# First chunk's queries and keys projected one sequence at a time, and the second head group's stack sent in two halves

**Trace summary.** How to read it: one execution, slowest core, us unless ns; L and a number is a source line. 1 busy time by engine, 2 the same in 40 slices (tenths; PEclk the granted TensorE clock), 3 DMA queues, 4 the chain that set the end, 5 groups by cost and what they waited for, 6 DMA issues and landing times.

```text
span 237.7 us, 5815 instructions
## 1 busy us (share of the span) xinstructions
PE 226.5 (95%) x1830; PEld 166.9 (70%) x1830; DVE 191.1 (80%) x791; ACT 165.1 (69%) x333; POOL 182.1 (77%) x334
## 2 busy tenths in 40 slices
PE   7998999999999999999998999999999999999994
PEld 7775657666667675666675766677788887787872
DVE  3699897998999889999799988288756796966753
ACT  5448767789687899687975696776667559555560
POOL 6489898999898989898999979256477564666551
PEclk9999999999999999999999999999999999999999
DMA  5717914741008712017624620033324330036201
GB/s 140 224 37 181 295 61 113 201 111 69 4 0 187 199 59 48 1 22 189 170 87 137 206 98 3 0 91 133 101 86 130 123 100 0 0 132 199 95 24 44
DMA packets 16303, 24.38 MB, mean 103 GB/s; under 512 B 3281, under 2 KB 5969, under 8 KB 16145
## 3 DMA queue, kind: packets, MB, share of 16 engines
q1 hardware_dynamic: 15840, 24.01, 35.0%
q10 hardware_dynamic: 432, 0.01, 0.1%
HBM read 13.39 MB, written 1.18 MB: 61 GB/s over the span
## 4 chain that ended last, share of the span: by engine, by line
PE 68%; DVE 17%; ACT 8%; issue 3%; DMA 1%; SPq 1%; DVEq 0%; ACTq 0%
PE bank L933 68%; DVE sc L728 7%; ACT pr L413 3%; ACT h_t L355 2%; ACT xn L368 1%; DMA qk_st<-qk 1%; DVE mx L728 1%; DVE sc L897 1%; DVE qk L643 1%; DVE h_lo L676 1%; DVE qk_st L825 1%; DVE ex L689 1%; DVE stats L631 1%; DVE struck L701 1%; ACT L592 1%
## 5 line engine op out<-in xcount | busy, mean ns | idle before, releaser
L299 POOL TENSOR_SCALAR sc<-sc,mx 128x256 f32<-128x256 f32 x256 | 121.9, 492 | 8.4 <-DVE mx L728 7.1
L728 DVE CUSTOM_DVE_ANT_0 sc<-bank,decay 128x256 f32<-128x256 f32 x256 | 91.1, 420 | 10.5 <-PE bank L933 10.4
L413 ACT ACTIVATE pr<-bank 128x512 f32<-128x512 f32 x128 | 69.4, 596 | 20.7 <-PE bank L933 20.7
L933 PE MATMUL bank<-id_f,sc 128*128 128x128 f32 x512 | 69.3, 277 | 2.6 <-ACT pr L413 2.1
L343 POOL TENSOR_TENSOR act_lo<-sc,act_hi 128x512 fp32r<-128x512 f32 x35 | 45.2, 1295 | 34.6 <-ACT act_hi L583 34.6
L933 PEld LDWEIGHTS bank<-id_f,sc 128*128 128x128 f32 x512 | 55.7, 141 | 16.6 <-issue 8.1
L891 DVE TENSOR_TENSOR pr<-bank,cwb 128x512 f32<-128x512 f32 x32 | 22.1, 689 | 15.5 <-PE bank L933 15.5
L933 PE MATMUL bank<-pr,v_one 128*32 128x256 f32 x512 | 34.3, 385 | 0.0
L592 ACT ACTIVATE bank<-bank 128x512 f32<-128x512 f32 x32 | 18.7, 583 | 20.3 <-PE bank L933 20.0
L897 DVE TENSOR_TENSOR sc<-pr,bank 128x512 f32<-128x512 f32 x36 | 24.8, 688 | 5.7 <-PE bank L933 2.4
L933 PE MATMUL bank<-h_hi,wgu_hi 128*128 128x512 f32 x72 | 28.8, 400 | 0.0
(11 more groups left out here) (112 smaller groups left out, 270.4 us busy)
## 6 DMA issues: line engine op xcount, KB each, us to landing
cwb<-cw_dram SPq DMA_DIRECT2D x64, 128.0 KB, 2.9
qk_st<-qk SPq DMA_DIRECT2D x60, 128.0 KB, 2.7
wgu_sb<-in_w_gu SPq DMA_DIRECT2D x1, 1152.0 KB, 5.4
wgu_sb<-in_x_t SPq DMA_DIRECT2D x4, 256.0 KB, 4.0
x_all<-in_x SPq DMA_DIRECT2D x1, 768.0 KB, 7.6
o_sum<-o_t SPq DMA_DIRECT2D x6, 128.0 KB, 2.1
o_val<-o_t SPq DMA_DIRECT2D x6, 128.0 KB, 2.1
out_dram<-wgu_sb SPq DMA_DIRECT2D x3, 256.0 KB, 3.1
```

The costliest lines, as they stand in the source:

```text
L299: last = nc.gpsimd.tensor_scalar(sc[:, n % RING, t, :], sc[:, n % RING, t, :], -1.0, mx[:, n % RING, t:t + 1], ALU.mult, ALU.add)
L413: nc.scalar.activation(pr[:, n % RING, :, :].rearrange("p a b -> p (a b)"), turn_bank(i, n)[:], ACT.Exp, scale=-1.0).then_inc(s["exp_done" ...
L728: last = nc.vector.tensor_tensor_reduce(sc[:, n % RING, t, :], ps_s[n % SB][:, t * SEQ:t * SEQ + SEQ], decay[:, t, :], float(HD) ** -0.5, ...
L933: return nc.tensor.matmul(o, l, r, start=start, stop=stop, skip_group_check=not check, is_transpose=transpose or None)
```

**Starting point.**

| what | value |
|---|---|
| time, median of 3 runs | 239.13 us (238.85 to 239.4) |
| profiled execution, its own time | 239.48 us |
| its span in the profile | 237.7 us |
| TensorE busy (matmul) | 226.5 us, 95% |
| VectorE busy | 191.1 us, 80% |
| GpSimd busy | 182.1 us, 77% |
| ScalarE busy | 165.1 us, 69% |
| transfers `qk` to `qk_st` | 60 of 128 KB, 2.7 us to landing |
| chain that ended last | TensorE 68%, VectorE 17%, ScalarE 8% |

**Computes.**

```python
mod = (silu(c) @ Wmod).reshape(8, 6, 1, -1)
sa, ca, ga, sb, cb, gb = (mod[:, i] for i in range(6))      # ga, gb kept at least 0.25 from zero
h = layernorm(x) * (1 + ca) + sa
q, k, v = h @ Wq.T + bq, h @ Wk.T + bk, h @ Wv.T + bv        # 16 heads of 8
scores = einsum('bqhd,bkhd->bhqk', q, k) * 8 ** -0.5
scores = scores * exp(-alpha * abs(i - j))
x = x + ga * ((softmax(scores) @ v) @ Wo.T + bo)
h = layernorm(x) * (1 + cb) + sb
probs = softmax(h @ Wr); top_p, top_i = top_k(probs, 2)
x = x + gb * (sum over experts of top_p * (silu(h @ Wg) * (h @ Wu)) @ Wd + shared expert)
```

**Change tried.** In the first chunk queries and keys are projected in two halves of 256 columns. The first sequence's half comes ahead of the second sequence's `first`, in place of three warming matmuls, in the two banks that the first sequence's `first` used; the second's follows when the other two banks are free. Each half is evicted (high part on ScalarE, low part on VectorE) by itself. The second head group's stack goes out as eight transfers of half the columns, the first sequence's four with a semaphore of their own, which the third quad waits for. On VectorE the modulation's evictions move behind the second quad's four heads, and on TensorE the modulation and the value projection move behind the first half of the first quad's transposes.

```diff
-        def stack_slot(eng, g, slot):
+        def stack_slot(eng, g, slot, cols=slice(0, CHUNK), done=None):
             bq, bk = SLOT_BLOCKS[slot]
-            eng.dma_start(qk_st[slot:P:SLOTS, :, g, :].bitcast(F32),
-                          qk[32 * g:32 * g + 32, bq:bk + 1:bk - bq, :].bitcast(F32)).then_inc(s_st[g], 16)
+            eng.dma_start(qk_st[slot:P:SLOTS, :, g, cols].bitcast(F32),
+                          qk[32 * g:32 * g + 32, bq:bk + 1:bk - bq, cols].bitcast(F32)).then_inc(done or s_st[g], 16)
...
+                if g > 1:
+                    for slot in range(SLOTS):
+                        stack_slot(sp, g, slot)
+                    return
+                for slot, (done, count) in ((0, ("qa_hi", 2)), (2, ("qa_lo", 1)), (1, ("qa_lo", 2)), (3, ("qa_lo", 2))):
+                    sp.wait_ge(s[done], count)
+                    stack_slot(sp, g, slot, seq_cols(0), s_sta)
                 for slot, (done, count) in ((0, ("qk_hi_ok", 2)), (2, ("qk_lo_ok", 1)),
                                             (1, ("qk_lo_ok", 2)), (3, ("qk_lo_ok", 2))):
-                    if g == 1:
-                        sp.wait_ge(s[done], count)
-                    stack_slot(sp, g, slot)
+                    sp.wait_ge(s[done], count)
+                    stack_slot(sp, g, slot, seq_cols(1))
...
+            def qk_hi_seq(b, ready, done):
+                for i in range(2):
+                    act_e.wait_ge(s[ready], i + 1)
+                    nc.scalar.activation(qk[:, (Q_HI, K_HI)[i], seq_cols(b)], ps_first[2 * b + i][:, 0:SEQ], ACT.Identity,
+                                         bias=vec_sb[:, (B_Q, B_K)[i]:(B_Q, B_K)[i] + 1], scale=1.0).then_inc(s[done], 1)
...
             h_first(1, "lnt_done", "h_ok")
+            qk_hi_seq(0, "qa_mm", "qa_hi")
             first_hi(1)
-            qk_hi_of(0, 0, ps_t[0])
-            qk_hi_of(0, 1, ps_t[1])
+            qk_hi_seq(1, "qk_mm", "qk_hi_ok")
...
+            def qk_lo_seq(b, ready, done):
+                for i in range(2):
+                    dve.wait_ge(s[ready], i + 1)
+                    bias = vec_sb[:, (B_Q, B_K)[i]:(B_Q, B_K)[i] + 1]
+                    nc.vector.scalar_tensor_tensor(qk[:, (Q_LO, K_LO)[i], seq_cols(b)], ps_first[2 * b + i][:, 0:SEQ], bias,
+                                                   qk[:, (Q_HI, K_HI)[i], seq_cols(b)].bitcast(F32), ALU.add,
+                                                   ALU.subtract).then_inc(s[done], 1)
...
             first_lo(1, 0)
             first_lo(1, 1)
-            head(0, 3)
-            qk_lo_of(0, 0, ps_t[0])
-            qk_lo_of(0, 1, ps_t[1])
+            head(0, QUAD - 1)
+            qk_lo_seq(0, "qa_hi", "qa_lo")
+            qk_lo_seq(1, "qk_hi_ok", "qk_lo_ok")
+            for n in range(QUAD, 2 * QUAD):
+                head(0, n)
             dve.wait_ge(s["bo_mm"], 1)
             dve.wait_ge(s["modb_mm"], 1)
...
-            for n in range(QUAD, 2 * QUAD):
-                head(0, n)
             dve.wait_ge(s["nmr_ok"], 1)
...
                 if i == 0 and g == 0:
                     pe.wait_ge(s["first_ok"], 2 * b + 2)
+                elif i == 0 and g == 1:
+                    pe.wait_ge((s_sta, s_st[g])[b], STACK)
...
                         if i == 0 and q == 1:
+                            pe.wait_ge(s["qa_lo"], 2)
+                        turn(i, q - 1, 0)
+                        if i == 0 and q == 1:
+                            pe.wait_ge(s["qk_lo_ok"], 2)
                             modulate_rest()
                             project_v(0, ps_m)
-                            pe.wait_ge(s["qk_lo_ok"], 2)
-                        turn(i, q - 1, 0)
...
+            def project_seq(b, done):
+                for i in range(2):
+                    mm(ps_first[2 * b + i][:, 0:SEQ], wa_sb[:, (W_Q, W_K)[i], :], h_t[:, seq_cols(b)]).then_inc(s[done], 1)
...
             lnt_first(1, "xn_ok", "lnt_done")
-            warm(3, ps_m)
+            pe.wait_ge(s["ld_attn"], 32)
+            pe.wait_ge(s["first_ok"], 2)
+            project_seq(0, "qa_mm")
             pe.wait_ge(s["h_ok"], 1)
             first(1, 0)
             first(1, 1)
-            pe.wait_ge(s["ld_attn"], 32)
-            project(0, 0, ps_t[0])
-            project(0, 1, ps_t[1])
             pe.wait_ge(s["first_ok"], 4)
-            mm(ps_o[:, 0:1], wa_sb[:, W_O, :], vec_sb[:, B_V:B_V + 1]).then_inc(s["bo_mm"], 1)
+            project_seq(1, "qk_mm")
```

More of the change, by code:

```diff
@@ L128, in build @@
             "stats_a mv_a vare_a rstd_a xn_a lnt_a h_a warm_ok first_mm first_hi first_ok bo_mm bo_ok gate_a gate_b gate_c gate_ok gabo_ok vone_ok pool_init eps_init lg_init whi_ok wlo_ok "
-            "stats_ok mv_ok vare_ok rstd_ok nmean_ok nmr_ok xn_ok lnt_done h_ok qk_mm qk_hi_ok qk_lo_ok v_mm v_ok "
+            "stats_ok mv_ok vare_ok rstd_ok nmean_ok nmr_ok xn_ok lnt_done h_ok qa_mm qa_hi qa_lo qk_mm qk_hi_ok qk_lo_ok v_mm v_ok "
             "s_done ttr_done nd_done t_done exp_done pv_done ot_ok c_done rs_ok token_ok ln_ok rec_ok norm_ok "
@@ L136, in build @@
         s_st = [sem(f"stacked{g}") for g in range(NG)]
+        s_sta = sem("stacked_first")
         s_cwb = [sem(f"cwb_in{u}") for u in range(ROUTED)]
@@ L841, in _ @@
             dve.wait_ge(s["decay_raw"], 1)
-            head(0, 0)
-            head(0, 1)
-            head(0, 2)
+            for n in range(QUAD - 1):
+                head(0, n)
             first_lo(1, 0)
             first_lo(1, 1)
-            head(0, 3)
-            qk_lo_of(0, 0, ps_t[0])
-            qk_lo_of(0, 1, ps_t[1])
+            head(0, QUAD - 1)
+            qk_lo_seq(0, "qa_hi", "qa_lo")
+            qk_lo_seq(1, "qk_hi_ok", "qk_lo_ok")
+            for n in range(QUAD, 2 * QUAD):
+                head(0, n)
             dve.wait_ge(s["bo_mm"], 1)
@@ L1129, in modulate_rest @@
             def modulate_rest():
+                mm(ps_o[:, 0:1], wa_sb[:, W_O, :], vec_sb[:, B_V:B_V + 1]).then_inc(s["bo_mm"], 1)
                 pe.wait_ge(s["ld_mod_b"], 16)
```

**Forecast.** VectorE, not the stack, was taken to bound the third quad's heads: 0.40 + 0.28 - 0.36 - 0.16 = 0.16 us later, handed on to the end, so 239.3 us against 239.13 before, range 238.4 to 240.2.

**After the run.** Change in run time: -0.39%.

The changed kernel is faster: 238.43 us against 239.44 us, medians of 22 runs each; the ratio is 0.9961, with a 95% interval of 0.9944 to 0.9978, or 0.93 us less (0.5 to 1.3). The forecast was 0.16 us more.

What follows compares the result with a forecast made beforehand.

Steps and rivals of the forecast that it cites:

- 0.28 us for ScalarE: First chunk: two new 256-column evictions fill 1.02 us from 11.50, so the first quads' two start 0.28 us later, VectorE's subtractions too.
- 0.40 us for four narrow subtractions in place of two wide: On VectorE, first chunk: four narrow subtractions of 0.47 us replace two wide of 0.74, adding 0.40 us.
- 0.36 us of idle ahead of the modulation, and 0.16 ahead of the heads, taken off: On VectorE up to the third quad's heads: idle of 0.36 us and 0.16 us goes, as modulation moves behind the heads.
- VectorE, and not the stack, decides when the heads run: Third quad: VectorE sets when its heads can run; they began at 20.77 us after only 0.16 us idle.
- The stack at best 0.1 to 0.4 us sooner, since its low parts are no sooner ready: First sequence's half stack: last two transfers need low parts, near 15.8 us against 15.92; lands at best 0.1 to 0.4 sooner.
- What the third quad gains or loses is handed on to the end: After the third quad: GpSimd waits for VectorE (1.15 us at 26.51), so the delay passes on; no later event recovers it.
- The strongest way to the other side: Stack early, VectorE's delays fall into idle, TensorE's whole 0.74 us wait comes off: 238.4 us; faster by over 0.2%: chance 0.24.

**Why the prediction was wrong.**

The forecast was 239.3 us, 0.16 us above the kernel before, from a sum of delays on VectorE up to the third quad's heads. Measured were 238.43 us, 0.93 us below it (0.5 to 1.3). The step that failed is that sum: two of its terms were too large, 0.68 us together where 0.11 was measured, and with the measured ones it gives a gain of half a microsecond. For the heads to make use of that, the stack's scores had to come as much sooner, for which the forecast allowed 0.1 to 0.4 us at best; they came 0.56 sooner.

**The main cause.** The third quad can start when two things are there: its half of the stack, and VectorE. The change brings both forward by about half a microsecond, and either alone stays hidden, wholly or for the most part, behind the other. Counted from the first quad's scores, its heads start at 10.29 us instead of 10.82. With the new order of work on VectorE and TensorE alone they started at 10.88, waiting 0.68 us for scores that waited for the stack; with the halved stack alone, at 10.63, with VectorE busy up to them; with both, and both sequences still projected at once, at 10.24. The lead is 0.53 us there, 0.59 at the fifth quad and 0.56 near 56 us, which lies within the interval of the measured gain.

**What the projection by sequence is for.** Not for the third quad: the new order and the halved stack gave its whole gain. Halving adds four transfers to a queue that issues one each 0.65 us, and the second chunk's first eviction, in which ScalarE writes its queries over those of the first, has to wait until the last of them is done. With order and halves alone that eviction slipped from 17.87 to 18.56 us, the scores near 56 us came at 46.66, later than the 46.46 of before, and the ratio was 0.9991. Projected by sequence, the first transfer is issued at 11.95 us instead of 15.16 (2.35 and 5.21 after the first scores), the queue ends sooner (its sixteenth transfer has its turn 14.86 us after the first scores instead of 15.52), and the eviction runs at 17.74. When the second chunk was given a buffer of its own, so that the eviction needed no transfer, the projection at once did as well: scores near 56 us at 46.00, ratio 0.9966.

**Step by step.** The sum was 0.40 + 0.28 - 0.36 - 0.16 = 0.16 us.

- *0.28 us for ScalarE: measured 0.* The two new evictions were taken to fill 1.02 us from 11.50 us on, the busy time of another pair, and so to push the next pair back from 12.29. (Even so the sum gives 12.52, or 0.23 us.) They fill 0.78 us in the chain (from 11.15 to 11.93) and fit into an idle stretch of 0.79; the next pair starts 2.34 us after the first scores in both kernels (12.29 - 9.95 and 11.94 - 9.60).
- *0.40 us for four narrow subtractions in place of two wide: measured 0.11.* From the first of them to VectorE's next work it is 15.65 - 14.07 = 1.58 us after; before, 16.27 - 14.44 less 0.36 us idle, or 1.47. The 0.47 us each came from a pair that followed ScalarE's evictions one by one. Four in a row fill 1.66 us, at 0.47 to 0.48 us each, so the next starts some 0.08 us ahead of the recorded end of the one before it. The Trainium skill's page Perfetto Trace Analysis (Per-engine timelines) says of VectorE and ScalarE that the recorded window runs to the acknowledged write, while the next instruction may begin to prefetch when execution is done; the overlap of 0.08 us in this trace agrees.
- *0.36 us of idle ahead of the modulation, and 0.16 ahead of the heads, taken off: right,* the second somewhat short. From the statistics to the heads VectorE took 1.45 us before (19.32 to 20.77) and 1.19 after, 0.26 less: the 0.16 shown as idle, and about 0.08 by which instructions run back to back overlap in the record. With the measured terms the sum is 0.11 - 0.36 - 0.26 = -0.51 us; the heads moved by -0.53.
- *VectorE, and not the stack, decides when the heads run: wrong.* Before, VectorE stood 0.16 us ahead of the heads for the scores, and TensorE 0.74 us ahead of the scores for the stack: the stack ended last. After, VectorE runs into the heads without idle. Both had to come forward.
- *The stack at best 0.1 to 0.4 us sooner, since its low parts are no sooner ready: wrong, 0.56.* The low parts did not set it. Before, SyncE issued the four transfers from 15.16 us on, behind the second high part, and the fourth had its turn at 17.29, when its data had lain ready since 15.93; it took 2.9 us to land. After, it has its turn at 15.91, 1.03 us sooner as counted from the first scores, but took 3.4 us, so 0.56 are left. With the new order and the halved stack alone it had its turn no sooner than before (7.36 and 7.34 us after the first scores), and landed 0.7 us sooner, as its 64 KB took 2.2 us. So in the new order the smaller transfers were enough for the third quad without the earlier turn (with the halved stack alone the fourth took 2.7 us; why is not shown).
- *What the third quad gains or loses is handed on to the end: right,* only with the other sign.

The strongest way to the other side, in which the stack lands early and the 0.74 us of TensorE's wait come off for 238.4 us, named the side that came and the mechanism in part. That 238.43 was measured is luck in the number: the wait fell to 0.32 us, not to zero, and the lead that the traces show at the third quad is 0.53 us.

Not settled: at the end the lead, counted from the first scores, is 0.8 us (226.9 against 227.7), 0.56 of it there near 56 us. The rest cannot be put down to the change: from those scores to the end the kernel before took 181.3 us, and the changed kernel 181.0 in one profile and 180.8 in the other, while the kernel with the halved stack alone, whose time did not fall, took 180.7. Nor is it known why the new order alone, with no lead near 56 us, measured 0.55 us below the kernel before (0.1 to 1.0).

**What to carry to other kernels.**

Where a stage waits for two things, list what ends each before costing either: a gain on one alone shows as new idle on the other, as the 0.68 us on VectorE did here with the new order alone. Cutting a transfer in two costs turns in the queue that issues it, so look up who waits for the last transfer of that queue, not only for the first; here that waiter took back the whole gain until it had a buffer of its own or the queue an earlier start. Size short instructions from a row of the same kind run back to back, and not from a pair that was paced by another engine.

**What was not expected of the hardware.**

- Issuing takes its own time: SyncE needed 0.65 us from one transfer to the next, so before the four of a stack took it 2.7 us (15.16 to 17.90), as long as one of 128 KB took to land (2.7 us, median), and the fourth stood 1.36 us with its data ready. The Trainium skill's page DMA: Bandwidth & Descriptors (Issuing engines are not separate DMA queues) calls the time to initiate a transfer usually small relative to the transfer; here it was a quarter of it for one of 128 KB, and as much as one landing for four in a row, and the measurement decides.
- Half the bytes are not half the time: the eight transfers of 64 KB took 2.2 us to land (median) and those of 128 KB 2.7, with single ones of either size from 2.1 to 3.4 us in the changed kernel. Its fourth took 3.4 us in one profile and 3.2 in the other; why is not shown.
- The first quad's scores started anywhere from 9.51 to 10.52 us in eight profiles, with the same instructions ahead of them. In the two that started earliest, four matmuls of 8 columns near 5 us took 0.51 us in all, in the others 0.86, at a granted clock of 1.00 (the upper level, 2.4 GHz) in the rows of that stretch. The other six still lie between 9.93 and 10.52 us, which was not followed. So two single profiles can differ by as much as this change is worth, before it begins to act.
